# The order of matmuls across two PSUM banks in a projection tile, and of three relus in the first period

**Profile.** How to read it: one execution, slowest core, us unless ns; L and a number is a source line. 1 busy time by engine, 2 the same in 40 slices (tenths; PEclk the granted TensorE clock), 3 DMA queues, 4 the chain that set the end, 5 groups by cost and what they waited for, 6 DMA issues and landing times.

```text
span 2063.6 us, 37759 instructions
## 1 busy us (share of the span) xinstructions
PE 2035.2 (99%) x12467; PEld 1210.0 (59%) x12467; DVE 1721.7 (83%) x3631; ACT 1244.1 (60%) x2120; POOL 368.1 (18%) x272
## 2 busy tenths in 40 slices
PE   6999999999999999999999999999999999999999
PEld 5556556665566665566655666655666556666554
DVE  8988888888898888898888988888888889888863
ACT  5655756656656556566566565565665666655634
POOL 1012211112211122111121111221111211112212
PEclk9999999999999999999999999999999999999999
DMA  5244433334324444233443244442334432334322
GB/s 191 77 141 144 161 107 117 133 138 163 141 81 146 139 146 159 100 124 133 138 163 134 86 143 137 154 156 98 128 134 138 163 128 92 143 130 160 117 92 77
DMA packets 125119, 271.00 MB, mean 131 GB/s; under 512 B 21592, under 2 KB 22112, under 8 KB 120928
## 3 DMA queue, kind: packets, MB, share of 16 engines
q1 hardware_dynamic: 124480, 270.06, 37.8%
q10 hardware_dynamic: 544, 0.01, 0.0%
HBM read 202.38 MB, written 67.63 MB: 131 GB/s over the span
## 4 chain that ended last, share of the span: by engine, by line
PE 95%; DVE 3%; ACT 1%; DMA 1%; issue 0%; POOL 0%; SPq 0%; DVEq 0%; POOLq 0%
PE pair L450 21%; PE pair L451 21%; PE pair L452 21%; PE pair L421 11%; PE pair L426 10%; PE pair L424 10%; DVE den_out L794 1%; DMA ab_row<-ab_rows 0%; PE pair L344 0%; DVE p_ring L815 0%; ACT p_ring L546 0%; DMA xs<-in_x_dram 0%; PE small L399 0%; DVE v_lo L827 0%; DVE p_lo L822 0%
## 5 line engine op out<-in xcount | busy, mean ns | idle before, releaser
L450 PE MATMUL pair<-p_hi,v_hi 128*128 128x512 f16 x2048 | 776.4, 379 | 2.6 <-DVE p_lo L822 1.9
L452 PE MATMUL pair<-p_hi,v_lo 128*128 128x512 f16 x2048 | 776.2, 379 | 0.0
L451 PE MATMUL pair<-p_lo,v_hi 128*128 128x512 f16 x2048 | 776.2, 379 | 0.0
L997 POOL TENSOR_TENSOR res<-res,y 128x512 f32<-128x512 f32 x255 | 361.1, 1416 | 1674.5 <-ACT y L572 1674.5
L815 DVE SCALAR_TENSOR_TENSOR p_ring<-ab_row,cols,p_ring 128x512 f32<-128x512 f32 x512 | 376.6, 747 | 127.2 <-ACT p_ring L546 127.2
L794 DVE SCALAR_TENSOR_TENSOR den_out<-den_row,cols 128x512 f32<-128x512 f32 x512 | 440.7, 925 | 0.0
L546 ACT ACTIVATE p_ring<-ab_row,cols 128x512 f32<-128x512 f32 x512 | 353.2, 699 | 125.7 <-DMA ab_row<-ab_rows 125.7
L421 PE MATMUL pair<-wmT_hi,h_hi 128*128 128x258 f16 x2016 | 388.4, 273 | 3.1 <-ACT y L572 2.9
L424 PE MATMUL pair<-wmT_lo,h_hi 128*128 128x258 f16 x2016 | 386.6, 273 | 0.0
L426 PE MATMUL pair<-wmT_hi,h_lo 128*128 128x258 f16 x2016 | 386.5, 273 | 0.0
L822 DVE SCALAR_TENSOR_TENSOR p_lo<-p_ring,p_hi 128x512 f16<-128x512 f32 x512 | 349.7, 686 | 36.5 <-ACT p_hi L554 33.0
(11 more groups left out here) (97 smaller groups left out, 937.6 us busy)
## 6 DMA issues: line engine op xcount, KB each, us to landing
res<-in_x_dram SPq DMA_DIRECT2D x256, 256.0 KB, 3.3
out_dram<-res SPq DMA_DIRECT2D x256, 256.0 KB, 2.6
xs<-in_x_dram SPq DMA_DIRECT2D x124, 512.0 KB, 6.6
den_row<-den_rows SPq DMA_DIRECT2D x32, 1024.0 KB, 4.7
ab_row<-ab_rows SPq DMA_DIRECT2D x64, 512.0 KB, 4.8
res<-in_x_dram SPq DMA_DIRECT2D x4, 512.0 KB, 9.3
wm_nat<-in_adj_dram SPq DMA_DIRECT2D x4, 256.0 KB, 7.8
den_rows<-cols SPq DMA_DIRECT2D x32, 8.0 KB, 1.6
```

What stands on the lines that cost most here:

```text
L450: pe.matmul(ps[:, :], v_hi[:, b[1], nt, chans], p_hi[:, hf, nt, :], start=(nt == 0), stop=False)
L451: pe.matmul(ps[:, :], v_hi[:, b[1], nt, chans], p_lo[:, hf, nt, :], start=False, stop=False)
L452: mm = pe.matmul(ps[:, :], v_lo[:, b[1], nt, chans], p_hi[:, hf, nt, :], start=False, stop=(nt == NT - 1))
L997: pool.tensor_tensor(res[:, k, :], res[:, k, :], y[:, k % 2, :], ALU.add).then_inc(s_add, 1)
```

**Timings so far.**

- device time, median of 3: 2064.33 us
- the profiled execution's own time: 2065.63 us
- its span: 2063.6 us
- mean granted TensorE clock: 0.997
- TensorE matmuls busy: 2035.2 us (99%), 12467 matmuls
- VectorE busy: 1721.7 us (83%)
- ScalarE busy: 1244.1 us (60%)
- GpSimd busy: 368.1 us (18%)
- share of the chain that ended last, TensorE: 95%
- matmuls of L450 to L452 (units): 2048 on each line
- matmuls of L421, L424, L426 (projection): 2016 on each line

**Reference program.**

```python
def gnn(x, wq, wk, wm, bm):                       # x: (32, 512, 1024)
    q = jnp.einsum('c,bcn->bn', wq, x)
    k = jnp.einsum('c,bcn->bn', wk, x)
    scores = q[:, None, :] + k[:, :, None]
    scores = jnp.where(scores > 0, scores, 0.01 * scores)
    att = jax.nn.softmax(scores, axis=-1)
    agg = jnp.einsum('bcn,bmn->bcm', x, att)
    out = jnp.einsum('oc,bcm->bom', wm, agg) + bm[None, :, None]
    return jax.nn.relu(out)

h = jnp.maximum(layernorm(x, axis=-1), 0.0)       # over the 1024 nodes
return x + gnn(h, wq, wk, adj, bm)                # wm is adj, (512, 512)
```

**Modification.** In `v_tile`, the loop over the two banks is now outermost: the twelve matmuls of bank 0 come ahead of the twelve of bank 1. In `period` of ScalarE, in the first period only, the relus of units 5 and 6 come ahead of the next batch's first two leaks and that of unit 7 right behind them; they stood between the p_upper and leak operations of that batch.

```diff
-                for ct in range(CT):
-                    hi, lo = h_hi[:, b[1], ct, nodes], h_lo[:, b[1], ct, nodes]
-                    for half, cols_of in enumerate((OH + QK, OH)):
-                        pe.matmul(ps[:, half, 0:cols_of], hi, wmT_hi[:, ct, half, 0:cols_of],
-                                  start=(ct == 0), stop=False)
-                    for half, cols_of in enumerate((OH + QK, OH)):
-                        pe.matmul(ps[:, half, 0:cols_of], hi, wmT_lo[:, ct, half, 0:cols_of], start=False, stop=False)
-                    for half, cols_of in enumerate((OH + QK, OH)):
-                        mm = pe.matmul(ps[:, half, 0:cols_of], lo, wmT_hi[:, ct, half, 0:cols_of],
-                                       start=False, stop=(ct == CT - 1))
+                for half, cols_of in enumerate((OH + QK, OH)):
+                    for ct in range(CT):
+                        hi, lo = h_hi[:, b[1], ct, nodes], h_lo[:, b[1], ct, nodes]
+                        bank, w_hi, w_lo = ps[:, half, 0:cols_of], wmT_hi[:, ct, half, 0:cols_of], wmT_lo[:, ct, half, 0:cols_of]
+                        pe.matmul(bank, hi, w_hi, start=(ct == 0), stop=False)
+                        pe.matmul(bank, hi, w_lo, start=False, stop=False)
+                        mm = pe.matmul(bank, lo, w_hi, start=False, stop=(ct == CT - 1))
                 mm.then_inc(s_v, 1)
...
                     n = nxt(b)
+                    if at(b, first):
+                        relu(b, 5)
+                        relu(b, 6)
                     leak(n, 0)
                     leak(n, 1)
+                    if at(b, first):
+                        relu(b, 7)
                     for nt in range(NT):
                         p_upper(n, nt)
                         if nt < NT - 2:
                             leak(n, nt + 2)
-                        if nt == 0:
+                        if nt == 0 and not at(b, first):
                             relu(b, 5)
-                        if nt == (1 if two else 3):
+                        if nt == (1 if two else 3) and not at(b, first):
                             relu(b, 6)
-                        if nt == (3 if two else 5):
+                        if nt == (3 if two else 5) and not at(b, first):
                             relu(b, 7)
```

**Outcome.** About level: a run takes 0.36% less time than it did.

The changed kernel takes 2057.02 us (median of 7 runs, 2055.35 to 2058.22), the kernel before on the same chips 2063.56 us (7 runs, 2062.19 to 2065.39). The ratio is 0.9964 with a 95% interval of 0.9954 to 0.9974, so 5.4 to 9.5 us are gained, about 7.4 by the ratio; the two medians differ by 6.5.

The account below looks back on a forecast made before the run. The prediction took TensorE, 99% busy, to bound the kernel. From 2064.3 us it took off 1.4 us for the first period, giving 2062.9 us (about 2055.6 with the bank price), range 2054 to 2065.5.

Parts of the forecast that it names:

- likeliest case: Whole kernel: the tile's excess stays, only the first period gains 1.4 us, giving 2062.9 us; within 0.2% had chance 0.55.
- TensorE bounds the kernel and a steady period holds no idle time on it: TensorE, 99% busy: only the spacing of its matmuls and the few holes of the first period count.
- the price of changing the bank: Projection tiles: the extra 1.2 ns per matmul pays for changing bank each time; 7.3 us to gain, held somewhat less likely.
- come with the short matmul: Projection tiles: the extra 1.2 ns per matmul belongs to short matmuls, so nothing moves; held somewhat likelier.
- Accumulating at once on the same columns costs nothing: Tile matmuls in one bank: a penalty is improbable; if 2 ns per short matmul, 12 us lost, 2075 us; slower 0.09.
- the wait of 2.55 us goes: First period: first tile no longer waits for unit 5's relu, but the third waits for v_lo; 1.4 us gained of 2.5.
- The moved hole brings a dip of the clock: First period, behind the second tile: the moved hole is followed by a clock dip like the earlier one of 0.64.
- With the bank price: Whole kernel: if changing the bank costs the extra 1.2 ns per tile matmul, the time is about 2055.6 us.

**Why the prediction was right in its range and wrong in its likeliest case.**

The kernel gained 7.4 us by the ratio of its runs, 6.5 us by their medians. The main cause is the pace of the projection tile: its 24 matmuls take 2633 ns in place of 2660. With the new order of the tile's matmuls alone the kernel took 0.9969 (0.9957 to 0.9982) of the time before. The pace hangs on which moving operand follows which (a moving operand is a half row block of the transposed wm, 516 bytes long and lying directly behind its neighbour): with the weight blocks and the banks left in their old sequence and the moving operands of the two halves taken six products apart, the tile took 2632.8 ns; with the moving operands in their old sequence and the weight blocks six products apart it kept 2660.2 ns.

- *TensorE bounds the kernel and a steady period holds no idle time on it, so the spacing of its matmuls is what counts.* Right but for small holes. 252 tiles x 27.3 ns are 6.9 us. In the 29 phases of the later periods 5.5 us arrived, where 8 x 29 x 27.3 ns would be 6.3. The steady periods did hold idle time: from the last matmul of a projection phase to the first of the next unit the starts lay 230 ns apart on average, where a tile's own distance is 110 ns. In the changed kernel they lie 277 ns apart, which takes back 1.4 us; another 0.7 us came from a shorter wait ahead of a small transpose between the units.
- *The tile carries 3.7 ns beyond its columns per matmul, a unit 2.5; this may be the price of changing the bank (7.3 us to gain) or come with the short matmul (nothing to gain), the second somewhat likelier.* This step failed, and with it the likeliest time of 2062.9 us. The size of the excess was right, 1.2 ns, and 27.3 / 24 = 1.1 ns of it came back. Neither reason was right. Banks alternating under the new order left 2633 ns, and banks grouped under the old order left 2660. And the excess doesn't come with a short matmul: with the same 24 short matmuls in the old order, but the weights' half blocks padded from 516 to 576 bytes, a tile took 2630.6 ns. The step missed a third reason, the addresses of the moving operands; that the two orders differ in these too was plain in the diff.
- *Accumulating at once on the same columns costs nothing.* Right: twelve in a row into one bank, each on the columns of the last, take 2632.9 ns a tile with the new order, and the same order with the banks in turn takes 2632.9 ns too.
- *In the first period the wait of 2.55 us goes, but the third tile waits for its v_lo, so 1.4 us are gained.* Right: with the relus moved alone, the first period shortened from 69.51 to 67.98 us, and the hole, now 2.62 us, stood behind the second tile. This is read from the trace; the whole time, 0.9996 of before (0.9987 to 1.0006), doesn't show it.
- *The moved hole brings a dip of the clock like the one before, 0.64 in 4.7 us.* Wrong in detail, without effect on the sum. Before, the 2.55 us of idle time were followed by a granted clock of 0.64; with the relus moved alone, 2.62 us of idle time were followed by 1.00. The old dip made the first tile take 4.6 us, but the second tile waited another 0.32 us for a relu, so by the trace the dip cost no time of its own; the third ran right behind the second.
- *With the bank price the kernel takes about 2055.6 us.* This branch came near the measured 2057.0 us, with the right size and the wrong mechanism. The result lies in the stated range because of this branch, so that the range held is in part luck.

The Trainium skill's page "TensorE: Matmul & The Clock Gate", section "Wait — 56ns, not 53.3ns?", gives the distance of starts of back-to-back matmuls of N columns at the full clock as N / 2.4 GHz + about 2.5 ns. An estimate from that figure is 110.0 and 109.2 ns for 258 and 256 columns, 2630 ns a tile. The kernel with padded half blocks agrees within 0.1 ns a matmul (110.0 and 109.2, 2630.6 ns in all), and so do the units (215.9 ns for 512 columns). The kernel before doesn't: its 2660 ns are 30 ns above, and this difference was a sign that something in the tile could be won.

**What to carry to other kernels.**

Where TensorE is back to back, take the mean distance of starts in a long stretch and compare it, column for column, with another stretch of the same kernel; one per cent of unexplained distance is worth looking for, and a row's duration doesn't show it. If there is an excess, look at where the moving operands lie before reordering banks or weight loads: padding the half blocks from 516 to 576 bytes did here as much as the new order. An order that changes the sequence of banks, weight blocks and moving operands together proves none of them the cause; only the runs that change one of them do.

**What the runs showed of the hardware that was not expected.**

- The pace of short matmuls depends on the sequence and place of their moving operands: 2660 ns for 24 of them with row blocks 516 bytes apart taken half by half, 2632 to 2633 ns in two other sequences of the same operands, 2630.6 ns with the blocks 576 bytes apart. Of the three sequences at 516 bytes only the slow one steps from a block onto the one lying directly behind it (twelve times a tile), and all three start from the same addresses; so the starts' alignment alone costs no more than some 2 ns a tile. No run changed that step alone. Whether the padding helped by the gap or by the aligned starts, and what in the read of the operand costs the 2 to 4 ns behind a matmul of 256 columns, stays open.
- Changing the PSUM bank at every matmul, loading one weight block four and two times in a row, and unlike lengths of 258 and 256 columns cost nothing measurable (each within 1 ns a tile, the added columns taken off).
- A faster TensorE meets the next engine. At the end of a projection phase of the changed kernel, the first unit's start comes 0.19 us after that of the last tile's last matmul; in the kernel before it was 0.14 us, and a tile's own distance is 0.11. The timelines, the changed kernel first and then the kernel before, where the row of two matmuls at 206.58 ends the last tile:

```profile
202.16 0.68 DVE L829 SCALAR_TENSOR_TENSOR v_lo<-pair,v_hi 128x512 f16<-128x512 f32 x1
...
202.89 0.27 PE L424 MATMUL pair<-wmT_hi,h_lo 128*128 128x256 f16 x1
203.07 0.10 PEld L447 LDWEIGHTS pair<-p_hi,v_hi 128*128 128x128 f16 x1 [0.20 <-issue]
203.08 0.39 PE L447 MATMUL pair<-p_hi,v_hi 128*128 128x512 f16 x1
```

```profile
206.58 0.38 PE L426 MATMUL pair<-wmT_hi,h_lo 128*128 128x258 f16 x2
...
206.83 0.39 PE L450 MATMUL pair<-p_hi,v_hi 128*128 128x512 f16 x1
```

  The first unit waits for the v_lo of the last tile but one, which VectorE starts only behind the small operations of the normaliser and ends at 202.84. Eight tiles gain 0.22 us, and the phase of this period, from its first tile to the next unit, fell from 21.31 to 21.15 us: 0.16. Over the 29 phases the mean distance of starts at this place rose from 230 to 277 ns. That this wait takes the rest is read from the trace and wasn't tested.
- Idle time of the same length was followed by a lower clock in one place and not in the other: 2.55 us ahead of the first tile by 0.64 (0.63 over the tile's own 4.59 us, a part of them at 1.2 GHz, the lower of TensorE's two levels), 2.62 us behind the second tile by 1.00 (2.4 GHz throughout).
